# Writing out the loop over six middle batches of an attention and mixture kernel

### What is the reference?

```python
a1 = _attn(q, k1, v1, causal=True)
a2 = _attn(q, ks, vs, causal=False)      # 32 tokens chosen by top_k
a3 = _attn(q, kw, vw, causal=True)
out = g[:, 0] * a1 + g[:, 1] * a2 + g[:, 2] * a3
x = x + out @ w_proj
```

### What was edited?

On each of the five engines the loop over batches becomes a loop of the Python program that writes the kernel. `b` is then a number, the body stands in the program six times (SP's seven times), and all values waited for and all addresses are constants. No step is moved to another place.

```diff
-            with sp.Fori(1, B) as b:
+            for b in range(1, B):
                 tb = b - 1
                 spill(tb)
...
-            with pool.Fori(1, B - 1) as b:
+            for b in range(1, B - 1):
                 for g in range(NG):
                     group(b, g, False, False)
...
-            with act.Fori(1, B - 1) as b:
+            for b in range(1, B - 1):
...
-            with pe.Fori(1, B - 1) as b:
+            for b in range(1, B - 1):
...
-            with dve.Fori(1, B - 1) as b:
+            for b in range(1, B - 1):
                 for g in range(NG):
                     group(b, g, False, False, chains)
```

### What does the profiler show before the change?

How to read it: one execution, slowest core, us unless ns; L and a number is a source line. 1 busy time by engine, 2 the same in 40 slices (tenths; PEclk the granted TensorE clock), 3 DMA queues, 4 the chain that set the end, 5 groups by cost and what they waited for, 6 DMA issues and landing times.

```text
span 2315.9 us, 46989 instructions
## 1 busy us (share of the span) xinstructions
PE 2151.7 (93%) x15920; PEld 1477.1 (64%) x15920; DVE 1751.5 (76%) x3916; ACT 1342.6 (58%) x3489; POOL 1079.1 (47%) x873
## 2 busy tenths in 40 slices
PE   5899999999999999999999999999999979996899
PEld 3566666666666666666666766666666644442898
DVE  4457668986888688868886887688778749948565
ACT  2466666665666666566656665666666558774000
POOL 1345545544554455445544454544445537875000
PEclk9799999999999999999999999999999989999899
DMA  4000000000000000000000000000000053432675
GB/s 111 1 1 1 1 6 4 1 5 6 4 1 5 6 4 2 5 6 4 1 5 6 4 2 4 8 2 2 3 8 1 1 173 155 171 147 92 232 228 167
DMA packets 35157, 91.86 MB, mean 40 GB/s; under 512 B 6032, under 2 KB 11792, under 8 KB 34640
## 3 DMA queue, kind: packets, MB, share of 16 engines
q1 hardware_dynamic: 21456, 52.94, 7.3%
q10 hardware_dynamic: 13440, 35.66, 3.9%
HBM read 47.43 MB, written 39.58 MB: 38 GB/s over the span
## 4 chain that ended last, share of the span: by engine, by line
PE 44%; issue 22%; POOL 17%; DVE 10%; ACT 5%; DMA 1%; SPq 1%; POOLq 0%; ACTq 0%; DVEq 0%
POOL prob L461 12%; PE banks L983 7%; PE banks L1001 5%; PE banks L1348 4%; ACT prob L651 4%; PE banks L1276 3%; PE banks L1282 3%; PE banks L1019 3%; POOL qk L467 3%; PE banks L894 2%; PE banks L898 2%; DVE nmax L1518 2%; PE banks L905 1%; PE banks L1326 1%; PE banks L910 1%
## 5 line engine op out<-in xcount | busy, mean ns | idle before, releaser
L461 POOL TENSOR_TENSOR prob<-prob,rec 128x768 f32<-128x768 f32 (+3 forms) x480 | 625.2, 1303 | 573.9 <-DVE rec L1527 573.9
L651 ACT ACTIVATE prob<-banks,nmax 128x384 f32<-128x384 f32 (+3 forms) x960 | 507.9, 537 | 224.2 <-DVE nmax L1518 223.2
L1518 DVE TENSOR_REDUCE nmax<-banks 128x2 f32<-128x768 f32 (+3 forms) x512 | 417.9, 816 | 91.2 <-PE banks L983 88.8
L1001 PEld LDWEIGHTS banks<-cst,prob 128*128 128x128 f32 x2496 | 291.5, 142 | 194.9 <-issue 119.1
L1001 PE MATMUL banks<-cst,prob 128*128 128x128 f32 x2496 | 357.9, 276 | 27.6 <-POOL prob L461 25.6
L983 PE MATMUL banks<-k1T,qT 128*128 128x128 f32 (+3 forms) x1024 | 375.5, 449 | 0.0
L983 PE MATMUL banks<-k3T,qT 128*128 128x128 f32 (+3 forms) x1024 | 361.0, 434 | 0.0
L467 POOL TENSOR_TENSOR qk<-ra,rb 128x512 f32<-128x512 f32 x128 | 172.2, 1345 | 201.2 <-DVE rb L1403 201.2
L983 PEld LDWEIGHTS banks<-k3T,qT 128*128 128x128 f32 x1024 | 185.9, 192 | 101.6 <-issue 61.2
L1527 DVE RECIPROCAL rec<-den 128x2 f32<-128x2 f32 x512 | 81.3, 159 | 212.5 <-ACT prob L651 169.5
L651 ACT ACTIVATION_READ_ACCUMULATOR prob<-banks,nmax 128x1 f32 x960 | 195.2, 203 | 0.0
(11 more groups left out here) (295 smaller groups left out, 4087.5 us busy)
## 6 DMA issues: line engine op xcount, KB each, us to landing
hidden_dram<-v ACTq DMA_DIRECT2D x32, 512.0 KB, 2.6
hidden_dram<-pTo ACTq DMA_DIRECT2D x32, 512.0 KB, 2.6
qk<-hidden_dram SPq DMA_DIRECT2D x22, 512.0 KB, 4.3
k3T<-hidden_dram SPq DMA_DIRECT2D x22, 512.0 KB, 4.2
pTo<-hidden_dram SPq DMA_DIRECT2D x20, 512.0 KB, 3.8
x2dram<-attT SPq DMA_DIRECT2D x8, 256.0 KB, 2.1
wide<-in_w_up SPq DMA_DIRECT2D x1, 1024.0 KB, 4.9
wide<-in_w_gt SPq DMA_DIRECT2D x1, 1024.0 KB, 7.0
```

The costliest lines, as they stand in the source:

```text
L461: pool.tensor_tensor(p, p, rec[:, u % 2].unsqueeze(2).to_broadcast([P, 2, span(u)]), ALU.mult)\
L651: ins = act.activation(probs(u)[:, a], score_tiles(u)[:, a], ACT.Exp, bias=nmax[:, u % 2, a:a + 1], accum_out=den[:, u % 2, a:a + 1])
L1001: mm = pe.transpose(turn_tiles(u)[:, a, tile(kb)], probs(u)[:, a, tile(kb)], ident)
L1518: dve.tensor_reduce(nmax[:, u % 2], score_tiles(u), AX.X, ALU.max, negate=True).then_inc(maxed.sem, 1)
```

### What were the times without the change?

| | us |
|---|---|
| median of three runs | 2318.68 (2316.03 to 2319.25) |
| the profiled execution | 2317.73 |
| its span, first to last instruction | 2315.9 |
| PE busy | 2151.7 (93%), 15920 matmuls |
| DVE busy | 1751.5 (76%) |
| ACT busy | 1342.6 (58%) |
| POOL busy | 1079.1 (47%) |

### What did the forecast say?

The prediction took PE's wait for code at five taken branches back, with clock falls, and register waits as the loop's cost: 18.7 + 6.7 = 25.4 us off 2317.73, adjusted to the runs' median 2293 us; range 2285 to 2302.

### What happened to the run time?

Run time went down by 1.2%.

The changed kernel takes 2289.77 us as the median of four runs (2288.99 to 2291.18), beside 2317.36 us before (four runs, 2315.22 to 2319.25). The ratio is 0.9883, with a 95% interval of 0.9868 to 0.9898: 27.6 us less, where 25.4 us less was forecast. Run once more in experiment 11 it took 2290.01 us, at a ratio of 0.9885 (0.9868 to 0.9901).

The account below looks back on a forecast made before the run.

Parts of the forecast that it names:

- The turns: Five taken branches back of the batch loop, PE the late engine: all go, saving 18.7 us.
- Rival (A): At the turns the clock falls anyway, only idle time goes: 16.9 us saved, 2302 us; chance 6%.
- The split of the turns: Of the five turns' price, 10.2 us is PE's idle matmul time and 8.5 us goes with four clock falls.
- DVE and ScalarE come back earlier, so they don't hold anything once PE has no branch: At a turn PE is the late engine; with its branch gone, the 1.17 us wait for k1T is next.
- The registers: Waits become constants in six batches: 0.38, 0.17, 0.28, 0.28 us for groups 0 to 3, 6.7 us in all.
- rival (B): Waits' share of groups 2 and 3 is real, chained DVE steps late: 39.7 us saved, 2279 us; chance 5%.
- a sign of being wrong for the registers: Groups 0 and 1 not at 57.06 and 53.99 us, or groups 2 and 3 shorter by over 0.5 us.
- The cover for POOL and SP: Their branches lie in time waiting for DVE and cost nothing; without that cover, 0.2 us each.
- More code: Loading the written-out body costs nothing, with fewer packets, as each turn back loads its target again.
- Rival (D): Code on small queues comes late, 1.2 us a block, up to 72 us added: 2365 us; chance 2%.
- Rival (C): PE's idle time at the turn stays without the branch; only 6.7 us go: 2312 us; chance 3%.
- the rule of a branch's own length: A compare-and-branch takes about 108 ns, so five would be 0.5 us and the sum almost the registers' alone.

Follow-up runs that it names:

- experiment 11: The changed kernel run once more, beside the runs of two others: 2290.01 us, ratio 0.9885 to the kernel before.
- experiments 1 and 2: Kernel before, PE, DVE, ACT and POOL loops with three or two batches in the body, registers kept: one or two branches back taken; 2303.54 and 2305.94 us.
- experiment 4: Changed kernel, but PE alone keeps its loop: 2312.18 us, ratio 0.9977 to the kernel before.
- Experiment 8: Kernel before, all loops kept, PE repeats its last step's four transposes six more times before the branch: 2319.98 us, ratio 1.0009.
- experiment 9: Kernel before, all loops kept, PE repeats its last step's four transposes two more times before the branch: 2316.87 us, ratio 0.9999.
- experiment 3: Kernel before with PE's loop alone written out; DVE, ACT, POOL and SP keep theirs: 2303.31 us, ratio 0.9945.
- experiment 6: Changed kernel, but ACT (ScalarE) alone keeps its loop: 2291.94 us, ratio 0.9888 to the kernel before.
- experiment 7: Changed kernel, but only POOL and SP keep their loops: 2289.54 us, ratio 0.988 to the kernel before.
- experiments 4 and 5: Changed kernel with one engine's loop kept: PE's in the first (2312.18 us), DVE's in the second (2301.65 us, ratio 0.9939 to the kernel before).
- experiment 10: Changed kernel with two buffers for the shared keys, chosen by the batch's parity: 2284.07 us, ratio 0.9861 to the kernel before.

### Why the prediction held, and where it did not

**The turns** (18.7 us forecast): all gone, with the idle time down to the wait for the keys and no fall of the clock in the batches. Rival (A) is out. That the five periods over the first were the turns' price and nothing else is shown by experiments 1 and 2, which remove some and keep the registers. One reading beside it was wrong: the four packets on q14 are the code of DVE and ScalarE, and PE's wait is for a packet on q8 (experiment 4).

**The split of the turns** (10.2 us of idle time, 8.5 for four falls): one turn without a fall was all that the forecast had for it. With the turns of experiments 1, 2 and 4, whose programs are alike there, it has more to stand on. Without a fall a turn costs 2.0 us (one case), with a low clock for 3.4 us 3.7 to 4.1 us (seven cases), and for 6.8 us 5.0 to 5.8 us (five cases). Experiment 8's pairs agree, and so do experiment 9's five turns.

**"DVE and ScalarE come back earlier, so they don't hold anything once PE has no branch"**: this step failed. I had taken DVE's first sequencer instruction for its return. Its first real one comes 2.4 us after that, which is 1.6 us late, and experiment 3 kept 0.7 us a turn. For ScalarE the step held: with its loop kept, no period is longer by more than 0.2 us (experiment 6). The miss for DVE didn't hurt the sum only because the change takes DVE's branch too.

**The registers** (6.7 us forecast, 8.6 measured): groups 0 and 1 came out as in batch 7, 57.05 and 53.99 us. Group 2 takes 57.57 us in batch 1 and 57.7 on average, 0.33 us less than before, and group 3 to the key copy 516.50 - 461.92 = 54.58 where it was 55.12, 0.54 us less. I had given each 0.28 us, the mean of groups 0 and 1. That term was mis-sized, and rival (B)'s mechanism was the reason, at a quarter and a third of its bounds: it is DVE that pays for registers, and the steps counted above lie in these groups. With 0.54 us, group 3 is over the 0.5 us that the prediction itself named as a sign of being wrong for the registers. The total came out near the forecast since the turns, two thirds of the gain, were read from periods of the same trace.

**The cover for POOL and SP**: right. With their loops kept the time is the same (experiment 7).

**More code** (nothing for its loading; "some ten fewer" packets on q8): right. 137 packets were read before and 128 after. On q14 it is 87 for 124, a larger drop than I spoke of. The pages of the single-engine runs share it out: with DVE's loop kept there are 110, with ACT's 104, with POOL's and SP's 84, so 23 and 17 packets fewer come from DVE and ACT, and three more from POOL and SP. Rival (D) has no place: groups 0 and 1 in all six written-out batches run as in batch 7. Its 1.2 us for a late block doesn't follow from its rows either; four packets in 3.1 us are 0.8 us each.

**Rival (C) and the rule of a branch's own length**: the turn is the wait for code (experiments 4 and 5), and PE's idle time went with the branch, so (C) is out. On the Trainium skill's page "Runtime: NRT & Kernel Launch" (section Instruction fetch mechanics) a taken branch to code that is no longer held stalls; PE's 3.3 to 3.9 us against 79 ns not taken, and POOL's 0.3 us, agree with it. The some 108 ns that the Trainium skill's page "Advanced Engine Details and Errata" (section Control Flow Timing) states are nearer to PE's branch not taken here (79 to 83 ns) than to its taken one.

Left open: why one of the five turns before had no fall of the clock, and why a fall lasted 3.4 us at some turns and 6.8 at others. That the two filler runs won nothing means that the saving of an artificial cover was not shown.

### What carries over to other kernels?

Price a loop by its periods, not by a chain's "issue" share: find a step that runs once a turn, compare the distances with and without a branch back between them, and use the copies of the body that are written out already as the control. Write out a loop's turn first on the engine that bounds the stage and then on those behind it, looking at each engine's first real instruction and not its sequencer's first. Then look at the wait that the turn had covered: here two buffers for one tile, easily chosen once `b` is a number, gave another 5.9 us.

### What did the runs show of the hardware?

- A branch back costs very different times by engine. PE's COMPARE_BRANCH takes 3.3 to 3.9 us whether or not others load code at that time; DVE's first real instruction comes 5.2 to 5.6 us after it, in two steps of 2.8 to 3.1 and 2.4 to 2.7 us; POOL, with the short body, goes on after 0.3 us. PE's branch ended 1.31 to 1.42 us after the end of a code packet at each of ten turns.
- Waits and addresses computed in registers are nearly free on PE, ACT and POOL (0.0 to 0.2 us in a batch), and cost 1.2 us on DVE, some 0.09 us for a step that waits for the step before it.
- Idle time with 24 more small matmuls in front of it, 1.7 to 2.3 us long, still saw the clock fall twice in five, and after 2.4 to 2.6 us with eight more in front it fell at all five turns; where PE idled 1.17 to 1.24 us at each opening it never fell.
- The stretch before the batches, the same code in every kernel but experiment 10's, ends between 292.6 and 297.3 us in the profiles. That is up to 0.2% of the time, as much as a small change would bring.
